# Routed experts of a transformer layer: the scatter-add in two column halves, twelve weight buffers, earlier weight requests

### What does this kernel compute?

```python
x = L0_attn_X                          # (4, 1024, 512): 4096 tokens of 512
E, K, H, F = (64, 6, 512, 192); CAP = 96
...
buf = jnp.zeros((E, CAP + 1, H)).at[se, slot].set(x[tok])[:, :CAP]
h = silu(einsum('ech,ehf->ecf', buf, w_gate)) * einsum('ech,ehf->ecf', buf, w_up)
out = einsum('ecf,efh->ech', h, w_down)
...
y = segment_sum(gathered * w, tok, num_segments=Tn)
x = x + gb * (y + shared)
```

### What was edited?

Each adding transfer becomes two, one for columns 0 to 255 and one for 256 to 511, each with its own semaphore chain (`sc0`, `sc1`) and its own index table (2 x token + half, into the output seen as rows of 256). The weight buffers go from eight to twelve; the gather buffers stay at eight. Experts 0 to 3 are requested before the wait for the last batch's router weights (`val_last`), experts 4 to 7 after it, 8 to 11 after the one-hot rows. Loops over the experts are written out on all engines. The parts of gb are formed ahead of the last extraction on VectorE.

```diff
-        NW = 8
+        NW = 12
+        NR = 8
         NY = 4
...
+            for e in range(4):
+                load_gate_up(sp, e)
+                load_down(sp, e)
             sp.wait_ge(s["val_last"], 1)
             store_weights(B - 1, s["w_last"])
             sp.dma_start(gbr[:, :], scr_mod[:, 5, :]).then_inc(s["fgb"], 16)
-            for e in range(4):
-                load_gate_up(sp, e, e, False)
-                load_down(sp, e, e, False)
+            for e in range(4, 8):
+                load_gate_up(sp, e)
+                load_down(sp, e)
...
             def scatter(e):
                 pool.wait_ge(s["ye"], e + 1)
-                if e:
-                    pool.wait_ge(s["sc"], e * 16)
-                pool.sem_inc(s["pas"], 1)
-                pool.indirect_dma_start(out, bass.IndirectOffsetOnAxis(ap=idu[:, e:e + 1], axis=0), ye[e % NY][:, :], None,
-                                        compute_op=ALU.add).then_inc(s["sc"], 16)
+                for h in range(2):
+                    if e:
+                        pool.wait_ge(s[f"sc{h}"], e * 16)
+                    pool.sem_inc(s["pas"], 1)
+                    pool.indirect_dma_start(out_halves, bass.IndirectOffsetOnAxis(ap=idh[h][:, e:e + 1], axis=0),
+                                            ye[e % NY][:, h * DHF:(h + 1) * DHF], None,
+                                            compute_op=ALU.add).then_inc(s[f"sc{h}"], 16)
...
+            for h in range(2):
+                dve.tensor_scalar(idh[h][:, :], pA[0:CAP, 0, 0:E], 2.0, float(h), ALU.mult, ALU.add).then_inc(s["idt"], 1)
...
                 if r >= NY:
-                    dve.wait_ge(s["sc"], (e - (NY - 1)) * 16)
+                    for h in range(2):
+                        dve.wait_ge(s[f"sc{h}"], (e - (NY - 1)) * 16)
```

More of the change, by code:

```diff
@@ L34 @@
 STK = 3 * DH + 1
+DHF = D // 2
 def chunk_steps():
@@ L221 @@
     "we7": "",
+    "we8": "",
+    "we9": "",
+    "we10": "",
+    "we11": "",
     "ga0": "an expert's rows gathered, by buffer",
@@ L243 @@
     "ye": "weighted rows",
-    "sc": "rows added to the output",
+    "sc0": "left half of the rows added to the output",
+    "sc1": "right half of them",
 }
@@ L383, in build @@
         onev = [at(f"onev{n}", (STK0 + 80 * KiB, 164 * KiB)[n], [1, GH * S]) for n in range(2)]
-        NW = 8
+        NW = 12
+        NR = 8
         NY = 4
         weg = [at(f"weg{n}", 6 * KiB * n, [P, KT, 2 * F]) for n in range(NW)]
-        wed = [at(f"wed{n}", (72 + 4 * n) * KiB, [FH + 1, 2, D]) for n in range(NW)]
-        gath = [at(f"gath{n}", 145 * KiB + 2304 * n, [CAP, HW]) for n in range(NW)]
+        wed = [at(f"wed{n}", (72 + 4 * n if n < 8 else 140 + 4 * n) * KiB, [FH + 1, 2, D]) for n in range(NW)]
+        gath = [at(f"gath{n}", 145 * KiB + 2304 * n, [CAP, HW]) for n in range(NR)]
         gt = [at(f"gt{n}", 104 * KiB + 1536 * n, [P, KT, CAP]) for n in range(2)]
@@ L400, in build @@
         idu = at("idu", 125 * KiB + 512, [CAP, E], U32)
+        idh = [at(f"idh{h}", (125 * KiB + 768, 144 * KiB)[h], [CAP, E], U32) for h in range(2)]
         oh = at("oh", 126 * KiB, [3 * B, E * CAP], BF16)
@@ L407, in build @@
         gbr = at("gbr", 142 * KiB, [B, D])
-        gbp = [at(f"gbp{n}", (65 + n) * KiB, [B, D], BF16) for n in range(3)]
-        gbq = [at(f"gbq{n}", (68 + 2 * n) * KiB, [B, D]) for n in range(2)]
+        gbp = [at(f"gbp{n}", (188 + n) * KiB, [B, D], BF16) for n in range(3)]
+        gbq = [at(f"gbq{n}", (192 + 2 * n) * KiB, [B, D]) for n in range(2)]
         for n in BATCH_SIGNALS:
@@ L418, in build @@
         s_xi, s_hw, s_pw = [s["xi0"], s["xi1"]], [s["hw0"], s["hw1"]], [s[f"pw{n}"] for n in range(4)]
-        s_we, s_ga = ([s[f"{x}{n}"] for n in range(NW)] for x in ("we", "ga"))
+        s_we = [s[f"we{n}"] for n in range(NW)]
+        s_ga = [s[f"ga{n}"] for n in range(NR)]
         s_wst, s_wwr = [s["wst0"], s["wst1"]], [s["wwr0"], s["wwr1"]]
@@ L451, in store_split, with load_gate_up, load_down @@
                 sp.dma_start(dst[part], t[k % 2][0:rows, 0:n].bitcast(F32)).then_inc(s_wwr[k % 2], 16)
-        def load_gate_up(sp, e, r, reused):
-            if reused:
+        def load_gate_up(sp, e):
+            if e >= NW:
                 sp.wait_ge(s["gue"], e - (NW - 1))
-            sp.dma_start(weg[r][:, :, :], w_gu[bass.ds(e, 1)].rearrange("o p k f -> (o p) k f")).then_inc(s_we[r], 16)
-        def load_down(sp, e, r, reused):
-            if reused:
+            sp.dma_start(weg[e % NW][:, :, :], w_gu[e]).then_inc(s_we[e % NW], 16)
+        def load_down(sp, e):
+            if e >= NW:
                 sp.wait_ge(s["dne"], e - (NW - 1))
-            sp.dma_start(wed[r][0:FH, :, :], w_dn[bass.ds(e, 1)].rearrange("o p k f -> (o p) k f")).then_inc(s_we[r], 16)
+            sp.dma_start(wed[e % NW][0:FH, :, :], w_dn[e]).then_inc(s_we[e % NW], 16)
         def evac_values(act, g, c):
@@ L649, in _ @@
             sp.dma_start(gbr[:, :], scr_mod[:, 5, :]).then_inc(s["fgb"], 16)
-            for e in range(4):
-                load_gate_up(sp, e, e, False)
-                load_down(sp, e, e, False)
+            for e in range(4, 8):
+                load_gate_up(sp, e)
+                load_down(sp, e)
             sp.wait_ge(s["lb_last"], 1)
             sp.dma_start(run_a[:, 2 * CAP:3 * CAP], lb[E:2 * E, :]).then_inc(s["mrg"], 16)
+            sp.wait_ge(s["w_last"], 16)
             sp.wait_ge(s["idx"], 1)
@@ L659, in _ @@
                     sp.dma_start(oh[B * n + b:B * n + b + 1, :], ohb[b][:, :]).then_inc(s["g12"], 16)
[L660 to L672, removed]
+            for e in range(8, E):
+                if e >= NW:
+                    load_down(sp, e)
+                    load_gate_up(sp, e)
+                else:
+                    load_gate_up(sp, e)
+                    load_down(sp, e)
         @block.gpsimd
@@ L778, in gather @@
             def gather(e):
-                if e >= NW:
-                    pool.wait_ge(s["ye"], e - (NW - 1))
+                if e >= NR:
+                    pool.wait_ge(s["ye"], e - (NR - 1))
                 pool.sem_inc(s["pas"], 1)
-                pool.indirect_dma_start(gath[e % NW][:, :], None, htab,
-                                        bass.IndirectOffsetOnAxis(ap=idu[:, e:e + 1], axis=0)).then_inc(s_ga[e % NW], 16)
+                pool.indirect_dma_start(gath[e % NR][:, :], None, htab,
+                                        bass.IndirectOffsetOnAxis(ap=idu[:, e:e + 1], axis=0)).then_inc(s_ga[e % NR], 16)
+            out_halves = out.rearrange("t (h d) -> (t h) d", h=2)
             def scatter(e):
                 pool.wait_ge(s["ye"], e + 1)
-                if e:
-                    pool.wait_ge(s["sc"], e * 16)
-                pool.sem_inc(s["pas"], 1)
-                pool.indirect_dma_start(out, bass.IndirectOffsetOnAxis(ap=idu[:, e:e + 1], axis=0), ye[e % NY][:, :], None,
-                                        compute_op=ALU.add).then_inc(s["sc"], 16)
+                for h in range(2):
[5 more added lines that the diff above has]
+                                            compute_op=ALU.add).then_inc(s[f"sc{h}"], 16)
+            for n in range(4):
+                pool.wait_ge(s_pw[n], 32)
             for z in wed + hte:
@@ L798, in _ @@
             pool.wait_ge(s["idt"], 2)
-            for e in range(NW):
+            for e in range(NR):
                 gather(e)
+            pool.wait_ge(s["idt"], 4)
             for e in range(E):
                 scatter(e)
-                if e + NW < E:
-                    gather(e + NW)
-            pool.wait_ge(s["sc"], 16 * E)
+                if e + NR < E:
+                    gather(e + NR)
+            for h in range(2):
+                pool.wait_ge(s[f"sc{h}"], 16 * E)
         @block.scalar
@@ L922, in _ @@
             xcopy(0, 0)
-            for e in range(4):
-                slot(e, e, True, e < 2)
+            for e in range(E):
+                slot(e, e, e + 1 < E, e < 2)
                 if e:
@@ L927, in _ @@
                 htcopy(e, e, e < 2)
[L928 to L937, removed]
             gbcopy(E - 1, E - 1, False)
@@ L1320, in _ @@
                 pass
+            dve.wait_ge(s["fgb"], 16)
+            link(dve.tensor_copy(gbp[0][:, :], gbr[:, :]))
+            link(dve.tensor_tensor(gbq[0][:, :], gbr[:, :], gbp[0][:, :], ALU.subtract))
+            link(dve.tensor_copy(gbp[1][:, :], gbq[0][:, :]))
+            link(dve.tensor_tensor(gbq[1][:, :], gbq[0][:, :], gbp[1][:, :], ALU.subtract))
+            link(dve.tensor_copy(gbp[2][:, :], gbq[1][:, :]))
             dve.wait_ge(s["vt_last"], 1)
@@ L1327, in _ @@
             dve.tensor_copy(run_a[:, CAP:2 * CAP], lb[0:E, :]).then_inc(s["lb_last"], 1)
[L1328 to L1334, removed]
             dve.wait_ge(s["mrg"], 16)
@@ L1370, in weighted @@
                 if r >= NY:
-                    dve.wait_ge(s["sc"], (e - (NY - 1)) * 16)
```

(47 more changed lines are left out.)

### Where does the old version spend its time?

One profiled execution on the slowest core, in us unless ns is written; L12 is line 12 of the kernel. 1 busy time (PEld: TensorE's weight loads), 2 busy tenths in 40 slices (PEclk: granted clock), 3 DMA queues, 4 the chain that ended last, 5 costly groups with the idle time before them and its releaser, 6 DMA issues. The chain is left out here.

```text
span 1998.5 us, 26535 instructions
## 1 busy us (share of the span) xinstructions
PE 1668.1 (83%) x9045; PEld 1004.3 (50%) x9045; DVE 1154.3 (58%) x2950; ACT 665.7 (33%) x1408; POOL 460.6 (23%) x384
## 2 busy tenths in 40 slices
PE   4288999878999987899998789999870888888893
PEld 0176554657655465765546566554650433433341
DVE  2556887755688775567877457787768212222221
ACT  2213555122355512235551132556210222222221
POOL 2000112610011261001126200112531233333332
PEclk9598999899899988989998899999995989998997
DMA  8776322327632232773223276322314989888873
GB/s 349 284 197 177 65 85 75 122 101 211 186 66 86 70 126 87 217 188 71 85 71 121 91 207 180 81 96 70 116 53 119 285 229 256 229 251 231 228 190 40
DMA packets 105402, 299.53 MB, mean 150 GB/s; under 512 B 23590, under 2 KB 24242, under 8 KB 99222
## 3 DMA queue, kind: packets, MB, share of 16 engines
q1 hardware_dynamic: 94012, 271.17, 44.6%
q0 software_dynamic: 11264, 26.75, 6.6%
HBM read 221.85 MB, written 75.47 MB: 149 GB/s over the span
## 5 line engine op out<-in xcount | busy, mean ns | idle before, releaser
L862 ACT ACTIVATE p_buf<-pA 128x512 f32<-128x512 f32 (+3 forms) x512 | 240.1, 497 | 240.0 <-PE pA L1474 174.9
L723 POOL TENSOR_TENSOR h_hi<-od,tmp 128x512 fp32r<-128x512 f32 x32 | 41.1, 1285 | 903.4 <-DVE tmp L1176 882.3
L1372 DVE SCALAR_TENSOR_TENSOR ye<-pC,gath,gbs 96x512 f32<-96x512 f32 x64 | 47.8, 747 | 281.9 <-DMA out<-ye,idu 261.5
L1639 PE MATMUL pA<-weg,gt 128*96 128x384 f32 x512 | 200.8, 541 | 1.1 <-ACT gt L898 0.6
L1470 PE MATMUL pA<-q_stk,k_stk 97*128 97x512 f32 (+3 forms) x512 | 192.0, 399 | 11.6 <-DMA q_stk<-mrow 10.5
L1454 PE MATMUL pD<-k_stk,q_stk 97*128 97x512 f32 (+3 forms) x512 | 191.8, 392 | 4.7 <-DVE mx L1147 4.7
L1147 DVE CUSTOM_DVE_ANT_0 pD<-pD,mask 128x512 f32<-128x512 f32 (+3 forms) x344 | 167.4, 508 | 16.4 <-PE pD L1454 14.3
L1500 PE MATMUL pC<-p_buf,ones 128*32 128x512 f32 (+3 forms) x1536 | 160.4, 505 | 0.0
L791 POOL DMA_INDIRECT out<-ye,idu x64 | 91.8, 1434 | 275.7 <-issue 210.3
L1487 PE MATMUL pC<-p_buf,v_rows 128*32 128x512 f32 (+3 forms) x1536 | 149.5, 492 | 0.9 <-ACT od L469 0.9
L1144 DVE TENSOR_REDUCE mx<-pD 128x1 f32<-128x512 f32 x168 | 112.2, 686 | 57.0 <-PE pD L1454 56.6
(11 more groups left out here) (225 smaller groups left out, 3194.3 us busy)
## 6 DMA issues: line engine op xcount, KB each, us to landing
weg<-in_w_gu SPq DMA_DIRECT2D x64, 768.0 KB, 7.4
q_stk<-scr_qk SPq DMA_DIRECT2D x48, 512.0 KB
k_stk<-scr_qk SPq DMA_DIRECT2D x48, 512.0 KB
wed<-in_w_dn SPq DMA_DIRECT2D x64, 384.0 KB, 5.6
scr_qk<-hi_s SPq DMA_DIRECT2D x64, 256.0 KB, 2.1
scr_qk<-lo_s SPq DMA_DIRECT2D x64, 256.0 KB, 2.3
x_rows<-in_x SPq DMA_DIRECT2D x10, 1024.0 KB, 9.3
wq<-scr_w SPq DMA_DIRECT2D x10, 1024.0 KB, 7.2
```

The lines of the kernel that those rows point to most:

```text
L862: act.activation(p_buf[n % NPB][:, j, q0:CH], score_bank[v % 3][:, q0:CH], ACT.Exp).then_inc(s["ex"], 1)
L1372: dve.scalar_tensor_tensor(out=ye[r % NY][:, :], in0=pC[0:CAP, r % 2, :], scalar=gath[r % NW][:, bass.ds(e + D, 1)], in1=gbs[r % 2][:, :], ...
L1639: last = pe.matmul(pA[0:CAP, r % 2, 0:2 * F], gt[r % 2][:, k, :], weg[r % NW][:, k, :], start=k == 0, stop=k == KT - 1)
```

### What were the times without the change?

| | |
|---|---|
| median of 3 runs | 1993.47 us |
| the profiled execution's own time, and its span | 2000.21 us, 1998.5 us |
| TensorE busy over the span | 1668.1 us (83%) |
| VectorE, ScalarE, GpSimd busy | 1154.3, 665.7, 460.6 us |
| mean DMA rate over the span | 150 GB/s |
| first expert's gate/up product starts | 1547.13 us |
| first and last adding transfer issued | 1567.43 us, 1987.15 us |

### What did the forecast say?

The prediction took the chain of adding transfers to bound the experts' stage; 23 us from the middle, some 10 from the start and 7 from the drain made 40 us, to about 1955 us, 8 times in 10 between 1908 and 2012.

### Faster or slower?

The kernel now needs 0.74% less time.

The kernel after takes 1980.16 us (median of 19 runs, 1969.65 to 1990.93); before, 1993.47 us over as many runs. The ratio is 0.9926, with a 95% interval of 0.9909 to 0.9943: 13 to 15 us less, a gain clear of noise but under 1%.

A forecast was written before the change was run, and what follows sets the result against it.

The forecast's parts named there:

- The chain of adding transfers, not TensorE, bounds the stage: Experts' stage: VectorE's write of `ye` waits 238.7 us for adding transfers; 6.53 us per expert against 5.28 while nothing waited.
- The 1910 us: Whole kernel if nothing else limited: all 64 experts at 5.28 us after 1567.43, plus about 10 us at the end.
- The split lets two transfers be under way, and GpSimd's issues, 4.71 us per expert, are then the next limit: GpSimd, per expert: two issues of 1.44 us, a 0.93 gather and three 0.30 gaps make 4.71 us, under TensorE's 5.28.
- About 6.0 us in place of 6.53 in the middle, 23 us over 44 intervals from one expert's addition to the next: Between 1660.28 and 1947.52 us: about 6.0 us per interval instead of 6.53, saving 23 us over 44.
- The DMA engines near their limit eat the gain: Experts' stage: engine share 1.03 at TensorE's pace; halves double adding packets at the same bytes, eating part of the gain.
- 7 us from the drain, where two chains overlap: Last experts, without weight loads, at 4.95 us each before: overlapping the two half-row chains saves 7 us.
- 10 us from the start, where transfers were slowest: First experts of the stage, where transfers were slowest: the split saves some 10 us more.
- Earlier requests and the rest at nothing: Weight requests made earlier and loops over experts written out: put at no saving.
- Eight preloaded experts shorten no wait by themselves: Weight loads: eight experts preloaded instead of four take a little load off the stage but shorten no wait.
- The way to a slower kernel, a half row that costs as much as a whole: DMA queues: 12 adding packets per engine and expert, not 6; chain 7 us per expert, time near 2015; slower overall: 0.19.
- The sum said 40 us: Whole kernel: savings from the middle, start and drain total 40 us, bringing the time to about 1955 us.
- a gain within 1%: Whole kernel: a time within 1% of before, chance 0.21, against 0.60 for faster by over 1% and 0.19 for slower.

### Why was the prediction right in direction and wrong in size?

The main cause of the small gain: the additions still form serial chains from expert to expert, and beside the weight loads half a row lands as late as a whole one, 5.5 us after its issue against 5.6, so in the middle of the stage an expert went from 6.64 to 6.46 us only. Two runs show it from both ends; each leaves something out of the result. With whole rows in two independent chains, even experts added into the output and odd ones into a tensor that nothing reads, the kernel took 1917.7 us at TensorE's 5.3 us per expert. With the halves kept and only the first twelve experts' weights loaded, which the later experts used again, it took 1915.72 us, a half landing in 3.3 us.

- *The chain of adding transfers, not TensorE, bounds the stage.* Right: both runs above took the chain out of TensorE's way, each in its own manner, and came out at TensorE's pace, 77 and 73 us under the kernel before on their chips. The 1910 us that the prediction worked out for that case was 6 to 8 us off.
- *The split lets two transfers be under way, and GpSimd's issues, 4.71 us per expert, are then the next limit.* Two are under way, but they are two halves of one expert. Each half of the next expert still waits until the same half of this one has landed, so an expert of the middle still takes the landing plus about 1 us, and the landing became only 0.1 us shorter.
- *About 6.0 us in place of 6.53 in the middle, 23 us over 44 intervals from one expert's addition to the next.* This is the step that failed, a term about twice too large: in the profiled execution the same 44 intervals took 6.28 us each and saved 11 us. With the halves and eight buffers they saved 0.6 us. The 6.0 was set between 5.28 and 6.53 on the count of packets and on how full the engines were; the landing time of a half beside the weight loads, which decides, wasn't in it.
- *The DMA engines near their limit eat the gain.* Wrong as a reason. The run with two chains of whole rows holds a share of 1.04 for over 200 us and TensorE doesn't stall. Load counts through the landing time: at TensorE's pace a whole row lands in 9.1 us there, in the kernel before, at 6.64 us per expert, in 5.6. A serial chain can't take 9.1 us in 5.28, so it holds the experts back, fewer weights are asked for, and landings shorten until chain and landing agree. That balance is our reading of the landing times; it would also explain why a shorter transfer gives back part of its gain to more weight traffic.
- *7 us from the drain, where two chains overlap.* Near, and for that reason: the last eight intervals, when no weights are loaded any more, took 33.6 us in place of 39.6. With whole rows put back and everything else of the change kept, they took 39.8.
- *10 us from the start, where transfers were slowest.* The size came out by luck: the first eleven intervals saved 11.3 us, but with whole rows put back and the rest kept they saved 9.9, so most of it needed no split. What shortened them stays open.
- *Earlier requests and the rest at nothing.* Against the saving at the start stands a cost that this left out: the first addition came 4.2 us late. VectorE waits 4.7 us for the rows of gb, because their use was moved to right behind the signal that releases their request.
- *Eight preloaded experts shorten no wait by themselves.* Borne out in the time: with whole rows put back and everything else of the change kept, the ratio was 0.998 (0.9958 to 1.0002). With the halves and eight buffers it was 0.9951 (0.9929 to 0.9973).
- *The way to a slower kernel, a half row that costs as much as a whole.* Half true: its landing takes as long, but the engines' time for an expert's gather and additions grew only from 1.90 to 2.14 us, and the chain became no longer.

The sum said 40 us. The profiled executions differ by 24.4 us, with 12 of the missing 15.6 us in the middle and 4.2 in the late start; the medians differ by 13.3. The time, 1980.16 us, lies within the range of 1908 to 2012, which held both no gain at all and TensorE's pace throughout, so it bears out no single step. To a gain within 1%, as measured, a chance of 0.21 had been given.

The Trainium skill, "DMA: Bandwidth & Descriptors", section "Rules for kernel authors", says why the chain is there: an accumulating DMA reads its destination and writes it later, and another write in between is lost, so one waits for the earlier one's semaphore. Every run here kept that wait between additions into the same bytes, so none shows such a loss. The same page of the Trainium skill, section "Queues, rings and completion order", says that each DMA engine takes the queues in turn by packets. The landing of 3.3 us without and 5.0 to 5.5 us beside the weight loads agrees with that, though no run here shows the order of packets.

### What carries over to other kernels?

When a serial chain of transfers bounds a stage, ask what the next link waits for. Cutting each transfer in two by columns leaves every chain as many links long, and helps only as far as a half lands sooner under the load of that stage, so read the landing time there and not at the end, where the load is gone. A chain becomes shorter when consecutive links are independent: two destinations for alternate experts gave TensorE's pace here, at landings of 9.1 us; merging them would be extra work that was not tried. And before moving an operation ahead on its engine, look when the data it needs is requested: here the request came 0.4 us after VectorE was ready for the rows, and VectorE waited 4.7 us.

### What was not expected of the hardware?

An adding transfer's landing depended more on what shared the queues than on its own size. A half took 3.3 us without weight loads, 5.0 beside weight loads and 5.5 beside weight loads and its sibling; a whole took 4.1 us without them, 5.6 in the kernel before and 9.1 at TensorE's full pace. At that pace the gate/up weights landed a median 22.4 us after their request (6.5 in the changed kernel), more than four experts later, and TensorE, with twelve weight buffers, was still busy all the time.
